# Layer 1's fast weights as one written-out program, with the next chunk's scores and exponentials made inside the present chunk

## The chip, the cores and the metric

The kernel runs on one core of a Trainium2 chip. The metric is the device time of one execution in microseconds; times given for a kernel are medians of several executions.

## The reference, cut to what matters

The whole program is a network of four layers, each with an attention part `s`, an expert part `g`, and `x = x + s * silu(g)`. Only the attention part of layer 1 is touched. It is a recurrence over chunks of 64 tokens with two matrices for each of 16 heads that are learned on the way:

```
def step(carry, xs):
    W_in, W_out = carry
    qi, ki, vi, li, lo, wi, wo = xs
    p_q = softmax(einsum('bnhd,bDhd->bnhD', qi, W_in))
    o = einsum('bnhD,bDhd->bnhd', p_q, W_out)
    p = softmax(einsum('bnhd,bDhd->bnhD', ki, W_in))
    grad_out = einsum('bnhD,bnhd->bDhd', -p, vi)
    a = einsum('bDhd,bnhd->bnhD', W_out, vi)
    s = sum(p * a, axis=-1, keepdims=True)
    g_z = -(p * a - p * s)
    grad_in = einsum('bnhd,bnhD->bDhd', ki, g_z)
    W_in = wi * W_in - li * grad_in
    W_out = wo * W_out - lo * grad_out
    return ((W_in, W_out), o)
```

`q` and `k` are SiLU of projections of the normalised input, `v` is a projection without it, `li`, `lo` and `wi`, `wo` are rates and decays for each chunk and head. The outputs `o` of all heads are projected by `Wo`. The scores of a chunk need the `W_in` that the chunk before it has left; nothing after the last chunk reads the two matrices.

## The kernel before, in words

The program goes through its stages in order. `layer1_attention` loads weights, makes rates and decays (`chunk_rates`) and the expert routing, and then calls `fast_weights`, whose stage begins and ends with a barrier of all engines.

There are two batches of 1024 tokens, so 16 chunks (`NC`) of 64 tokens, and 8 pairs of heads (`HP`) in two groups `g` of four. Both batches and both heads of a pair lie side by side, so that most tiles have 128 partitions. For each chunk these steps are done:

- The projections `qk` (four pieces `qk0` to `qk3`, two head pairs each) and `v` (two pieces), and their copies by ScalarE, with SiLU for q and k.
- The turned (token by token) forms `kt` and `vt` of k and v, two pieces each: four transposes by TensorE, then one read by VectorE that multiplies by the rate (L2688).
- For each group: scores (TensorE, L2565, into the PSUM tile `ps_z[g]`, `l_z` in the profile), maximum (L2714), subtraction (L2715), exponential (ScalarE, L2672), sum, reciprocal, product (L2719 to L2721) on VectorE.
- `pt`, the transposes of k's probabilities, with the copy `ptok`, and `ot`, the output `o` with the copy `oT`.
- The slopes `a` (TensorE, L2591, again into `ps_z[g]`), and four VectorE instructions on them (L2729 to L2732).
- `grad_out` into `ps_g` (L2607, L2610) and `grad_in` into `ps_z[g]` (L2622).
- The decays on GpSimd (POOL, L2769) of `win`, `wout` and `woutT` (`l_wout_t`, the same matrix turned), two instructions each, and the updates on VectorE (L2739, L2741, L2748).
- `y`, the projection by `Wo` (L2536).

All projections, transposes, outputs and `y` go through two PSUM banks `ps_m` (`l_m`) in turn: each may be written when the reader of the tile before last has finished. This list is called `chunk`, and its order, written by hand in the code of each engine, sets what waits for what. The engines run `Fori` loops of `NC // 2` passes with two chunks in each (even and odd buffers of `qk`, `vT`, `ktok`, `vtok`), so waits compare a semaphore with a value that is worked out in a register. While chunk c is worked on, the projections and turned tiles of c+1 are made, with `% NC` in the last, whose tiles nobody uses. The scores of a group of c+1 wait for that group's input update; in the order of VectorE all of the softmax of a chunk is ahead of its slopes.

`Lanes` and `Chain` (used by other stages already) are as follows: each engine's program is a Python generator that yields a due time before each piece of work, and `Lanes.run` merges the programs of an engine by due time. Due times set the order of an engine's instructions and nothing else. `Chain` counts dependent instructions of one engine, and `settle` waits for the last of them.

Of the kernel before, what the change touches and what calls it, by code (L numbers as in the profile page):

```python
# [10 lines left out]
F32 = mybir.dt.float32  # L11
# [5 lines left out]
P = 128  # L17
# [2394 lines left out]
CH = 64  # L2412
# [5 lines left out]
def fast_weights(nc, tag, xn, wqk, wv, wo, win0, wout0, woutT0, decay_in, decay_out, rate_in, rate_out, y, ident):  # L2418

    with nc.cleanup_on_exit(), ExitStack() as ctx:
        sb = lambda name, shape, dt=F32: ctx.enter_context(nc.sbuf_tensor(f"{tag}_{name}", shape, dt))
        sem = lambda name: nc.alloc_semaphore(f"{tag}_{name}")
        win, wout, woutT = (win0, wout0, woutT0)
        qk = [sb(f"qk{i}", [P, HP, 2, 2, CH]) for i in range(2)]  # L2430
        vT = [sb(f"vT{i}", [P, HP, 2, CH]) for i in range(2)]
        ktok = [sb(f"ktok{i}", [P, HP, 2, F]) for i in range(2)]
        vtok = [sb(f"vtok{i}", [P, HP, 2, F]) for i in range(2)]
        prob = [sb(f"prob{g}", [P, 4, 2, 2, CH]) for g in range(2)]
        mx = [sb(f"mx{g}", [P, 16]) for g in range(2)]
        sm = [sb(f"sm{g}", [P, 16]) for g in range(2)]
        ptok = [sb(f"ptok{g}", [P, 4, 2, F]) for g in range(2)]
        pa = [sb(f"pa{g}", [P, 4, 2, F]) for g in range(2)]
        ssum = [sb(f"ssum{g}", [P, 2, 4]) for g in range(2)]
        oT = [sb(f"oT{g}", [P, 4, 2, CH]) for g in range(2)]  # L2440
        ps_z = [ctx.enter_context(nc.psum_tensor(f"{tag}_z{g}", [P, 2, 512], F32)) for g in range(2)]
        ps_g = ctx.enter_context(nc.psum_tensor(f"{tag}_g", [P, 2, 512], F32))
        ps_m = [ctx.enter_context(nc.psum_tensor(f"{tag}_m{g}", [P, 512], F32)) for g in range(2)]
        z_ready, a_ready, go_ready, gi_ready = sem("z_ready"), sem("a_ready"), sem("go_ready"), sem("gi_ready")
        misc_ready = sem("misc_ready")
        act_free = sem("act_free")
        ve_free = sem("ve_free")
        shifted = sem("shifted")
        exp_done = sem("exp_done")
        normed = sem("normed")  # L2450
        gz_done = sem("gz_done")
        win_new, wout_new = sem("win_new"), sem("wout_new")
# [1355 lines left out]
```

## Time and profile before

| | us |
|---|---|
| median of 3 runs | 2707.0 (2702.2 to 2726.41) |
| profiled execution, its own time | 2711.72 |
| its span | 2709.9 |
| TensorE, VectorE, ScalarE, GpSimd busy | 2209.6, 1643.0, 1065.0, 539.6 |

PE is TensorE's matmul, PEld its weight loads, DVE VectorE, ACT ScalarE, POOL GpSimd. Busy time is a sum over the whole program. A timeline row gives start, length, engine, line, operation, tiles, a count where like instructions are merged, and in brackets how long the engine was idle before it and what ended that. A matmul of float32 data appears in the profile as two.

### The profile page before, as it was taken

What the parts mean: (1) busy time and instruction counts of PE and PEld (TensorE: products, weight loads), DVE (VectorE), ACT (ScalarE), POOL (GpSimd) and SP (SyncE); (2) the same over time, 40 slices, a digit from 0 to 9 for tenths busy, and PEclk for the clock granted to TensorE, in tenths of its full rate; (3) what the DMA queues carried; (4) which work ended last, traced back from release to release, by engine and by line L of the source; (5) the groups of instructions that cost most, each with busy time, mean ns of one, the idle gap of its engine ahead of it and who ended that gap; (6) DMA issues with size and microseconds to landing.
All of it is one profiled execution on the core that took longest, in us unless ns stands there. A gap on an engine that the chain in (4) does not pass through costs nothing. (4 is left out here: it accounts for less than half of the span.)

```text
span 2709.9 us, 42983 instructions
## 1 busy us (share of the span) xinstructions
PE 2209.6 (82%) x15816; PEld 1064.8 (39%) x15816; DVE 1643.0 (61%) x3519; ACT 1065.0 (39%) x1835; POOL 539.6 (20%) x484
## 2 busy tenths in 40 slices
PE   5788878998478888884556999967999759999998
PEld 3233543443377777773421222232334312222222
DVE  5763743444378887874056666517785557777772
ACT  2244222333133333331322555533222216776776
POOL 0000200000033434434110000000676401111110
PEclk8789888999699999997875787777999859999999
DMA  2420001110300000001212000010000152121110
GB/s 72 102 49 7 2 25 48 70 46 23 78 2 0 0 0 0 0 0 59 87 43 75 19 10 19 1 53 13 16 20 16 38 146 53 48 51 49 48 40 24
DMA packets 64741, 98.39 MB, mean 36 GB/s; under 512 B 15198, under 2 KB 34423, under 8 KB 62647
## 3 DMA queue, kind: packets, MB, share of 16 engines
q1 hardware_dynamic: 59836, 84.99, 11.6%
q0 software_dynamic: 1952, 6.83, 0.7%
q10 hardware_dynamic: 2816, 4.80, 0.5%
q8 instruction: 79, 1.29, 0.2%
q14 instruction: 58, 0.48, 0.1%
HBM read 74.20 MB, written 22.00 MB: 35 GB/s over the span
## 5 line engine op out<-in xcount | busy, mean ns | idle before, releaser
L1765 DVE TENSOR_REDUCE l3a_mpart<-l_bank 128x1 f32<-128x512 f32 x512 | 328.6, 685 | 113.7 <-PE l_bank L1676 110.9
L1875 ACT ACTIVATE l_scratch<-l_bank 128x512 f32<-128x512 f32 x512 | 284.0, 597 | 136.3 <-PE l_bank L1815 136.3
L1875 ACT ACTIVATE f_scratch<-f_bank 128x512 f32<-128x512 f32 (+3 forms) x384 | 164.6, 491 | 160.5 <-PE f_bank L1827 111.9
L1676 PE MATMUL l_bank<-l3a_kst,l3a_qst 48*128 48x512 bf16 x512 | 165.3, 405 | 28.9 <-DMA l3a_kst<-k_parts 25.5
L1796 PE MATMUL l_bank<-l_scratch,l_v 128*32 128x512 f32 (+2 forms) x1600 | 180.8, 524 | 1.9 <-ACT l0a_o_sb L1861 1.8
L1815 PE MATMUL l_bank<-l3a_qst,l3a_kst 50*128 50x512 bf16 x512 | 164.2, 387 | 14.5 <-ACT l_scratch L1875 12.0
L828 DVE TENSOR_TENSOR f_hidden<-f_hidden,f_gate 128x512 f32<-128x512 f32 x128 | 88.6, 693 | 143.9 <-ACT f_hidden L805 143.9
L2359 POOL TENSOR_TENSOR mixer_out<-mixer_out,f_gate 128x512 f32<-128x512 f32 x64 | 80.9, 1264 | 447.2 <-ACT mixer_out L2349 447.2
L1761 DVE CUSTOM_DVE_ANT_0 f2a_masked_out<-f_bank,const_mask_row 128x128 f32<-128x128 f32 (+3 forms) x256 | 113.5, 486 | 57.0 <-PE f_bank L1676 57.0
L805 ACT ACTIVATE f_hidden<-f_psh,f_w 128x512 f32<-128x512 f32 x128 | 88.0, 687 | 151.6 <-PE f_psh L783 151.6
L1676 PE MATMUL f_bank<-f2a_kst,f2a_qst 48*128 48x512 bf16 (+3 forms) x384 | 109.0, 414 | 29.4 <-DMA f2a_kst<-k_parts 20.0
L783 PE MATMUL f_psh<-normed,f_w 128*128 128x512 f32 x256 | 131.8, 602 | 0.0
L1815 PE MATMUL f_bank<-f2a_qst,f2a_kst 50*128 50x512 bf16 (+3 forms) x384 | 118.6, 398 | 13.8 <-ACT f_scratch L1875 10.2
L789 PE MATMUL f_pso<-f_hidden,f_w 128*128 128x512 f32 x256 | 129.8, 594 | 0.0
L1676 PEld LDWEIGHTS l_bank<-l3a_kst,l3a_qst 48*128 48x128 bf16 x512 | 31.1, 95 | 223.2 <-DVE l3a_mpart L1765 180.5
L1765 DVE TENSOR_REDUCE f2a_mpart<-f_bank 128x1 f32<-128x512 f32 x128 | 83.6, 686 | 51.9 <-PE f_bank L1676 51.7
L1761 DVE CUSTOM_DVE_ANT_0 l0a_masked_out<-l_bank,const_mask_qk 128x256 f32<-128x256 f32 (+1 forms) x256 | 88.1, 402 | 41.3 <-PE l_bank L1676 40.4
L2852 POOL TENSOR_TENSOR l_acc<-l_acc,l_wv 128x512 f32<-128x512 f32 x72 | 98.6, 1374 | 44.9 <-DVE l_wv L3061 43.9
L2769 POOL TENSOR_TENSOR l_win<-l_win,l_decay_in 64x512 f32<-64x512 f32 x64 | 66.4, 1038 | 200.1 <-PE l_z L2565 198.2
L1796 PE MATMUL f_bank<-f_scratch,f_v 128*32 128x512 f32 (+3 forms) x768 | 104.7, 625 | 0.0
L1871 ACT ACTIVATE l_scratch<-l_wide 128x1024 f32<-128x1024 f32 (+1 forms) x72 | 63.5, 882 | 95.7 <-PE l_wide L1824 95.3
L2769 POOL TENSOR_TENSOR l_wout<-l_wout,l_decay_out 64x512 f32<-64x512 f32 x64 | 66.5, 1039 | 119.6 <-PE l_z L2591 116.8
(544 smaller groups left out, 4432.4 us busy)
## 6 DMA issues: line engine op xcount, KB each, us to landing
f_gate<-gate_rows SPq DMA_DIRECT2D x64, 256.0 KB, 3.9
f_gate<-gate_rows SPq DMA_DIRECT2D x8, 1024.0 KB, 7.6
f_w<-in_f_w_dram SPq DMA_DIRECT2D x16, 256.0 KB, 2.9
f2m_gate<-gate_rows SPq DMA_DIRECT2D x16, 256.0 KB, 3.2
q_slices<-l0q_part SPq DMA_DIRECT2D x24, 128.0 KB
k_parts<-l0k_part SPq DMA_DIRECT2D x12, 256.0 KB, 3.9
l0a_qst<-q_slices SPq DMA_DIRECT2D x16, 192.0 KB, 4.5
l0a_kst<-k_parts SPq DMA_DIRECT2D x16, 192.0 KB, 4.8
```

The costliest lines, as they stand in the source:

```text
L783: mm = pe.matmul(ps_h[(k % ring) * kinds + m][:, :], w1[u][:, m * F + c * P:m * F + (c + 1) * P], xn[:, s * SL:(s + 1) * SL], start=True, ...
L789: pe.matmul(ps_o[s][:, :], w2[u][:, c * P:(c + 1) * P], hidden[:, (k - lag) % ring, :], start=False, stop=False, skip_group_check=True).th ...
L805: ac.activation(out, src, act, bias=w1[u][:, F + c:F + c + 1], scale=act_scale).then_inc(act_done, 1)
L828: ve.tensor_tensor(part, part, gate[u][:, s * SL:(s + 1) * SL], ALU.mult).then_inc(gated, 1)
L1676: mm = pe.matmul(bank[:, col:col + nk], qst[u % SLOTS][half, s, p, q4 * P:(q4 + 1) * P], kst[u % SLOTS][half, 0 if shared_keys else p, k0: ...
L1761: ins = ve.tensor_tensor_reduce(masked_out[i % 2][:, col:col + nk], bank[:, col:col + nk], kit.mask_row[:, 4 * P - nk:4 * P] if mode == "c ...
L1765: ins = ve.tensor_reduce(mpart[n % 2][:, c, part:part + 1], bank[:, 0:nk], AX.X, ALU.max)
L1796: mm = pe.matmul(ps_o[32 * j:32 * j + 32, off:off + w], v9[:, at:at + 32], prob[g % ring][:, r, p, c0:c0 + w], start=k == 0, stop=g + 1 == ...
L1815: mm = pe.matmul(bank, kst[u % SLOTS][half, 0 if shared_keys else p, kt * P:(kt + 1) * P], qst[u % SLOTS][half, s, p, off:off + w], start= ...
L1875: ac.activation(prob[g % ring][:, 1 - i % 2, i // 2, c0:c0 + w], st[e % nst][:, c0:c0 + w], ACT.Exp, scale=scale).then_inc(probs_ready, 1)
L2769: ins = po.tensor_tensor(v, v, k.unsqueeze(2).broadcast_to([64, 8, F]), ALU.mult)
L2852: po.tensor_tensor(acc[i % 2][:, :], acc[i % 2][:, :], wv[k % 4][:, :], ALU.add).then_inc(added, 1)
```

## The change

`fast_weights` is written anew with the same arithmetic on the same tiles. Its loops over chunks become a plain Python loop that writes out all 16 chunks, with constants in every wait. Four tables, `PE_AT`, `ACT_AT`, `DVE_AT` and `POOL_AT`, give each piece of a chunk a due time within a period of 26, and `chunk_of` says for which chunk a piece is made: those in `AHEAD` (scores `z`, projections, turned tiles, maximum, subtraction and exponential) for the next one, `y` for the one before, all others for the present one.

- The scores, maxima, subtractions and exponentials of chunk c+1 stand inside chunk c. For group 0 they follow `grad_in` and the input update of group 0; for group 1 the last projection `qk3` stands ahead of them.
- The slopes wait for the subtraction (which empties `ps_z[g]`), no longer for the normalised probabilities, and stand ahead of `pt` and `ot` on TensorE.
- The decays of `woutT` wait for the slopes' matmuls, those of `wout` for the output matmuls, with a semaphore each; before, both came in turn after the slopes.
- The updates of `win` of both groups come ahead of those of `wout`; the second output update stands behind the first group's subtraction and `kt0`.
- The last chunk has no slopes, gradients, updates or decays, and no projections for a chunk after it.

```
+AHEAD = ("z", "qk", "v", "kt", "vt", "max", "sub", "exp")
+LEARNING = ("a", "go", "gi", "pt", "slope", "in", "out")
...
+    def chunk_of(c, n):
+        what = n.rstrip("0123")
+        if what in AHEAD:
+            c += 1
+            return c if c < NC and (c + 1 < NC or what not in ("kt", "vt")) else None
+        if what == "y":
+            return c - 1 if c else None
+        return None if c + 1 == NC and what in LEARNING else c
...
+        def scores(c, g):
+            if c:
+                pe.wait_ge(win_new, 2 * c - 1 + g)
+            pe.wait_ge(*has_read((c, f"qk{2 * g + 1}")))
...
+        def slopes(c, g):
+            pe.wait_ge(shifted, 2 * c + g + 1)
+            pe.wait_ge(*has_read((c, f"v{g}")))
+            if c:
+                pe.wait_ge(wout_new, 2 * c - 1 + g)
...
+        for c in range(NC):
+            for n in PE_AT:
+                of = chunk_of(c, n)
+                if of is None:
+                    continue
+                yield at(PE_AT, c, n)
+                if n[:-1] in steps:
+                    steps[n[:-1]](of, int(n[-1]))
+                else:
+                    misc(of, n)
...
+        def shift(c, g):
+            chain.settle(ve)
+            ve.tensor_tensor(segments(prob[g]), ps_z[g][:, :, :].rearrange("p k (s n) -> p (k s) n", n=CH),
+                             mx[g][:, :].unsqueeze(2).broadcast_to([P, 16, CH]), ALU.subtract).then_inc(shifted, 1)
...
-                        for g in range(2):
-                            po.wait_ge(z_ready, it * 4 + (2 * cc + g + 1))
-                            decay(win, g, decay_in, c).then_inc(win_decayed, 1)
-                        for g in range(2):
-                            po.wait_ge(a_ready, it * 4 + (2 * cc + g + 1))
-                            decay(wout, g, decay_out, c).then_inc(wout_decayed, 1)
-                            decay(woutT, g, decay_out, c).then_inc(wout_decayed, 1)
...
+                elif n[:-1] == "turned":
+                    po.wait_ge(a_ready, 2 * c + g + 1)
+                    decay(woutT, g, decay_out, c).then_inc(turned_decayed, 1)
+                else:
+                    po.wait_ge(misc_ready, number[(c, f"ot{g}")] + 1)
+                    decay(wout, g, decay_out, c).then_inc(wout_decayed, 1)
```

VectorE from one chunk to the next, before: the end of a chunk (reads of `vt`, updates) and the start of the next. The numbers behind tile names are groups or buffers; `l1_m0` and `l1_m1` are the two banks.

```order
L2754 REGISTER_ALU
L2688 REGISTER_ALU
L2688 TENSOR_TENSOR l1_vtok1<-l1_m1,l1_rate_out 128x512
L2748 TENSOR_TENSOR l1_win<-l1_z0,l1_win 64x2x4x64 x2
L2736 REGISTER_ALU
L2739 TENSOR_TENSOR l1_wout<-l1_g,l1_wout 64x2x4x64 x2
L2741 TENSOR_TENSOR l1_wout_t<-l1_g,l1_wout_t 128x2x4x64
L2748 TENSOR_TENSOR l1_win<-l1_z1,l1_win 64x2x4x64 x2
L2712 REGISTER_ALU
L2714 TENSOR_REDUCE l1_mx0<-l1_z0 128x16
L2706 REGISTER_ALU
L2715 TENSOR_TENSOR l1_prob0<-l1_z0,l1_mx0 128x1024
```

VectorE at the same place after the change.

```order
L2696 TENSOR_TENSOR l1_wout<-l1_g,l1_wout 64x2x4x64 x2
L2698 TENSOR_TENSOR l1_wout_t<-l1_g,l1_wout_t 128x2x4x64
L2653 TENSOR_REDUCE l1_mx0<-l1_z0 128x16
L2657 TENSOR_TENSOR l1_prob0<-l1_z0,l1_mx0 128x1024
L2648 TENSOR_TENSOR l1_ktok1<-l1_m0,l1_rate_in 128x512
L2696 TENSOR_TENSOR l1_wout<-l1_g,l1_wout 64x2x4x64 x2
L2698 TENSOR_TENSOR l1_wout_t<-l1_g,l1_wout_t 128x2x4x64
L2653 TENSOR_REDUCE l1_mx1<-l1_z1 128x16
L2657 TENSOR_TENSOR l1_prob1<-l1_z1,l1_mx1 128x1024
L2648 TENSOR_TENSOR l1_ktok1<-l1_m1,l1_rate_in 128x512
L2648 TENSOR_TENSOR l1_vtok1<-l1_m0,l1_rate_out 128x512
L2648 TENSOR_TENSOR l1_vtok1<-l1_m1,l1_rate_out 128x512
```

All updates lay ahead of the first maximum, and the reads of turned tiles ahead of the updates. Now the reads stand behind the subtractions, one between the two groups, and the second output update lies between the groups.

TensorE before, from the last matmuls of `grad_out` to the scores of the next chunk.

```order
L2610 MATMUL l1_g<-l1_ptok1,l1_vtok0 64x64 x2
L2486 REGISTER_ALU
L2513 MATMUL l1_m1<-const_ident,l1_vT1 128x128 x4
L2486 REGISTER_ALU
L2536 MATMUL l1_m0<-l1_oT0,l1_wo 128x128 x4
L2536 MATMUL l1_m0<-l1_oT1,l1_wo 128x128 x4
L2622 MATMUL l1_z1<-l1_pa1,l1_ktok0 64x64 x16
L2561 REGISTER_ALU
L2565 MATMUL l1_z0<-l1_qk1,l1_win 128x2x64 x8
L2559 REGISTER_ALU
L2565 MATMUL l1_z1<-l1_qk1,l1_win 128x2x64 x8
```

TensorE after the change, from the last projection of the next chunk to the slopes of that chunk.

```order
L2559 MATMUL l1_g<-l1_ptok1,l1_vtok1 64x64 x2
L2492 MATMUL l1_m1<-normed,l1_wqk 128x128 x4
L2530 MATMUL l1_z1<-l1_qk0,l1_win 128x2x64 x8
L2501 MATMUL l1_m0<-const_ident,l1_qk0 128x128 x4
L2505 MATMUL l1_m1<-const_ident,l1_vT0 128x128 x4
L2505 MATMUL l1_m0<-const_ident,l1_vT0 128x128 x4
L2521 MATMUL l1_m1<-l1_oT0,l1_wo 128x128 x4
L2521 MATMUL l1_m1<-l1_oT1,l1_wo 128x128 x4
L2543 MATMUL l1_z0<-l1_wout_t,l1_vT0 64x64 x16
L2496 MATMUL l1_m0<-normed,l1_wv 128x128 x4
L2543 MATMUL l1_z1<-l1_wout_t,l1_vT0 64x64 x16
L2496 MATMUL l1_m1<-normed,l1_wv 128x128 x4
```

The scores of the second group followed those of the first, at the chunk's start. Now they stand behind `qk3`, which uses the bank `l1_m1`; the same bank held the transposes of `kt0` two bank uses earlier (the banks change parts from chunk to chunk, so that above VectorE reads `kt0` of another chunk from `l1_m0`), and the two matmul runs of the slopes stand ahead of the transposes of the probabilities.

## Rows read from the trace of the kernel before

**Rows 1.** The page, part 1: busy us (share of the span) and instructions.

```profile
PE 2209.6 (82%) x15816; PEld 1064.8 (39%) x15816; DVE 1643.0 (61%) x3519; ACT 1065.0 (39%) x1835; POOL 539.6 (20%) x484
```

**Rows 2.** Windows, core 0: us; PE, PEld, DVE, ACT, POOL busy; clock, DMA, GB/s.

```profile
758.00:1252.50 494.50, 406.12 (x6532) 368.29 (x6530) 400.68 (x514) 167.10 (x239) 212.94 (x192) 0.95 0.00 0
...
300.00:360.00 60.00, 57.37 (x1108) 40.59 (x1101) 49.72 (x123) 12.82 (x29) 10.41 (x10) 0.99 0.01 3
```

**Rows 3.** Waits of the stage (755 to 1255): us in total, times, longest.

```profile
DVE l_pa L2729 <- PE l_z L2591: 50.7, 32, 3.0
...
DVE l_vtok L2688 <- PE l_m L2513: 32.9, 32, 2.3
```

**Rows 4.** Timeline of DVE: first-group maxima of chunks 0, 3, 4, 15; last update.

```profile
760.22 1.22 DVE L2714 TENSOR_REDUCE l_mx<-l_z 128x16 f32<-128x1024 f32 x1 [1.10 <-PE l_z L2565]
...
852.99 1.22 DVE L2714 TENSOR_REDUCE l_mx<-l_z 128x16 f32<-128x1024 f32 x1
...
882.48 1.22 DVE L2714 TENSOR_REDUCE l_mx<-l_z 128x16 f32<-128x1024 f32 x1
...
1221.33 1.22 DVE L2714 TENSOR_REDUCE l_mx<-l_z 128x16 f32<-128x1024 f32 x1
...
1250.84 1.38 DVE L2748 TENSOR_TENSOR l_win<-l_z,l_win 64x512 f32<-64x512 f32 x2
```

**Rows 5.** Timeline of DVE: start us, us, engine, line, operation, [idle before].

```profile
787.79 1.39 DVE L2739 TENSOR_TENSOR l_wout<-l_g,l_wout 64x512 f32<-64x512 f32 x2
...
789.80 1.38 DVE L2748 TENSOR_TENSOR l_win<-l_z,l_win 64x512 f32<-64x512 f32 x2
...
791.21 1.22 DVE L2714 TENSOR_REDUCE l_mx<-l_z 128x16 f32<-128x1024 f32 x1
...
792.47 1.22 DVE L2715 TENSOR_TENSOR l_prob<-l_z,l_mx 128x1024 f32<-128x1024 f32 x1
...
796.00 1.21 DVE L2719 TENSOR_REDUCE l_sm<-l_prob 128x16 f32<-128x1024 f32 x1
...
798.68 1.21 DVE L2719 TENSOR_REDUCE l_sm<-l_prob 128x16 f32<-128x1024 f32 x1
...
802.47 0.69 DVE L2729 TENSOR_TENSOR l_pa<-l_z,l_ptok 128x512 f32<-128x512 f32 x1 [1.04 <-PE l_z L2591]
...
804.64 0.69 DVE L2732 TENSOR_TENSOR l_pa<-l_pa,l_ptok 128x512 f32<-128x512 f32 x1
```

**Rows 6.** Timeline: durations of a read, transposes, a projection, its copy, and scores.

```profile
873.80 1.28 DVE L2688 TENSOR_TENSOR l_ktok<-l_m,l_rate_in 128x512 f32<-128x512 f32 x2
...
870.71 0.66 PE L2513 MATMUL l_m<-const_ident,l_qk 128*128 128x128 f32 x4
...
987.01 1.16 PE L2501 MATMUL l_m<-normed,l_wqk 128*128 x8
...
988.21 0.60 ACT L2642 ACTIVATE l_qk<-l_m 128x512 f32<-128x512 f32 x1 [1.12 <-PE l_m L2501]
...
1002.54 2.02 PE L2565 MATMUL l_z<-l_qk,l_win 128*128 128x128 f32 x16 [0.22 <-issue]
```

**Rows 7.** One line's instructions (min/median/max ns), then groups of POOL's decays.

```profile
L2732 DVE TENSOR_TENSOR l_pa<-l_pa,l_ptok x32: 691/692/1007, 773.7 to 1239.2; 128x512 f32<-128x512 f32 x32
...
L2769 POOL TENSOR_TENSOR l_wout_t<-l_wout_t,l_decay_out 64x512 f32<-64x512 f32 x64 | 80.0, 1250 | 4.3
...
L2769 POOL TENSOR_TENSOR l_wout<-l_wout,l_decay_out 64x512 f32<-64x512 f32 x64 | 66.5, 1039 | 119.6 <-PE l_z L2591 116.8
```

**Rows 8.** Timeline of PE behind its wait in chunk 2, and that window.

```profile
843.71 1.11 PE L2513 MATMUL l_m<-const_ident,l_vT 128*128 128x128 f32 x4 [1.97 <-DVE l_ktok L2688]
...
843.60:846.90 3.30, 3.19 (x69) 2.75 (x70) 1.34 (x3) 0.00 (x0) 0.00 (x0) 0.50 0.00 0
```

**Rows 9.** DMA: instruction queue of 300 to 360 us; a small transfer of 700 to 1260.

```profile
q8 instruction: 9, 0.15, 1.0%
...
l_rate_in<-rates SPq DMA_DIRECT2D x2, 64.0 KB, 2.6
```

More of the change, by code:

```diff
@@ L2502, in project_qk @@
                                        wqk[:, w, 2 * i + j, :], tokens(c), start=True, stop=True)
-                return mm
-            def project_v(pe, bank, i, c):
+            elif what == "v":
                 for j in range(4):
-                    mm = pe.matmul(bank[:, j * 128:(j + 1) * 128].rearrange("p (b n) -> p b n", b=2),
-                                   wv[:, 4 * i + j, :], tokens(c), start=True, stop=True)
-                return mm
-            def turn(pe, bank, sources):
-                for j, src in enumerate(sources):
-                    mm = pe.transpose(bank[:, j * 128:(j + 1) * 128], src, ident[:, :])
-                return mm
@@ new lines, in slopes @@
+        def slopes(c, g):
+            pe.wait_ge(shifted, 2 * c + g + 1)
+            pe.wait_ge(*has_read((c, f"v{g}")))
+            if c:
+                pe.wait_ge(wout_new, 2 * c - 1 + g)
+            for j in range(4):
+                for h in range(2):
+                    for b in range(2):
+                        r = slice(64 * h, 64 * h + 64)
+                        mm = pe.matmul(ps_z[g][64 * b:64 * b + 64, h, j * 64:(j + 1) * 64], vT[c % 2][r, 4 * g + j, b, :],
+                                       woutT[r, 4 * g + j, b, :], start=True, stop=True, skip_group_check=True)
+            mm.then_inc(a_ready, 1)
@@ new lines, in grad_in @@
+        def grad_in(c, g):
+            pe.wait_ge(sloped, 2 * c + g + 1)
+            pe.wait_ge(*has_read((c, f"kt{g}")))
+            for j in range(4):
+                for b in range(2):
+                    r = slice(64 * b, 64 * b + 64)
+                    for h in range(2):
+                        mm = pe.matmul(ps_z[g][64 * h:64 * h + 64, b, j * 64:(j + 1) * 64], ktok[c % 2][r, 4 * g + j, h, :], pa[g][r, j, h, :],
+                                       start=True, stop=True, skip_group_check=True)
+            mm.then_inc(gi_ready, 1)
@@ new lines, in _ @@
+        for i, x in enumerate(made[:10]):
+            yield start + 2 * i
+            misc(*x)
+        yield start + 20
+        scores(0, 0)
+        scores(0, 1)
+        steps = dict(z=scores, a=slopes, go=grad_out, gi=grad_in)
+        for c in range(NC):
+            for n in PE_AT:
[7 more added lines that the diff above has]
+                    misc(of, n)
```

515 lines of the change are left out of this document (225 added, 290 removed).

## The prediction

> **What bounds the kernel now.** I read the page first: TensorE (PE) is busy for 82% of the span [rows 1], but that is an average over stages, so I turned to the windows of the one stage that changes, 758 to 1252.5 us [rows 2]. There PE is busy for 406.1 of 494.5 us (82%), VectorE (DVE) for 400.7 (81%) and the granted clock is 0.95. Neither engine is full, so the stage is bound by waits between them. The waits of DVE name them: 50.7 us for the 32 products of the slopes and 32.9 us for the 32 turned values [rows 3]. That is 83.6 us in 16 chunks, 5.2 us each.
>
> Next comes the length of a chunk, from the maxima that begin one [rows 4]: chunk 0 at 760.22, chunk 15 at 1221.33, so 461.1/15 = 30.74 us; the stage ends at 1252.22 (1250.84 + 1.38), 492.0 us after the first maximum. What DVE itself needs in a chunk comes from start to start in its timeline [rows 5]: maxima and subtractions of both groups 4.79 (791.21 to 796.00); sum, reciprocal and product 2.68 a group (796.00 to 798.68), 5.36; slopes 2.17 to the fourth instruction and some 0.63 for that one, 5.6 for two; an output update 2.01 (787.79 to 789.80), 4.02; an input update 1.41 (789.80 to 791.21), 2.82; four reads of turned tiles at 0.6 (two take 1.28 [rows 6]), 2.4. The sum is 25.0 us. So 5.7 of the 30.74 us are DVE waiting, and 25.0 is the floor under any order of this work.
>
> **What the change removes.** (a) The two waits of 5.2 us a chunk. Scores, maxima and exponentials of chunk c+1 lie inside chunk c, and the slopes' matmuls are ahead of the probabilities' transposes in PE's order, so ps_z holds the slopes' input when DVE has normalised. What is late then is PE's transpose of the second group's probabilities; the copy of the first (0.60 on ScalarE) ends while DVE normalises the second group (2.68). I cost this wait at nothing, up to 1.6 us if PE is behind: its chain from the turned values to the next scores is some 17 us without a pause. (b) In the last chunk no learning. (c) Register arithmetic and branches: DVE and PE wait on constants. The engines' work runs from start to start with 0.04 us or less between dependent instructions already, so nothing on DVE (791.21 + 1.22 to 792.47 [rows 5]). On PE the removed steps show no row of their own, so I leave them at nothing; a gain there would end in a wait for DVE. ScalarE keeps its two table loads, POOL its 12 decays.
>
> **What it adds.** (d) A wait before the second group's maxima. Only two PSUM banks carry projections and transposes; the fourth q/k projection needs the bank of the keys' first transpose, which DVE reads behind the first subtraction, and the second group's scores need that projection. From the first maximum: 1.26 to the subtraction, 1.14 on to the read (it starts 0.08 before the subtraction's 1.22 are over), read 0.69, projection 1.16 [rows 6], ScalarE 0.60, scores 2.02, and 0.2 for four hand-overs: 7.1 us. Meanwhile DVE does maximum, subtraction, read and the output update, 1.26 + 1.14 + 0.6 + 2.01 = 5.0. The wait is 2.0 us a chunk (2.1 with the rounding, I take 2.0). Behind it stand maximum, subtraction and all three other reads, and PE waits for those.
> (e) A wait before the last read of turned values. Its transposes need the bank freed by the read behind the second subtraction: 0.69 + 0.66 of transposes [rows 6] + 0.17, against two reads of 0.6: 0.3 us.
> (f) POOL's decays now run beside DVE's normalisation; before, POOL spent 116.8 us waiting for the slopes' matmuls, which lie behind it [rows 7]. The product of the slopes with both inputs in SBUF took 0.69 us in the median and 1.01 at most [rows 7], the long ones while POOL was decaying, and POOL's decay of the turned weights has a mean of 1250 ns against 1039 for the same shape elsewhere. So the two take turns. The product of probabilities with its reciprocals (1.22) has both inputs in SBUF too, and no row shows it beside POOL. Bounds: 0 and one decay (1.04) for each of the four such products, 4.2 us. Nearest row: 0.3 for one of two. I take 0.5 a chunk.
> The Trainium skill (SBUF — State Buffer, the section with the single rule on port contention) says that a VectorE instruction with two SBUF inputs and a GpSimd instruction that reads SBUF hold one port pair in turn, each for its whole length. The rows of the slopes' product agree. By that rule alone the upper bound stands if POOL is always met at a start, and the time would be 52 us more; by the rows, 0.5 a chunk.
> (g) PE's clock. Before, PE waits 1.97 us for the read of the keys, and the next 3.3 us run at 0.50, which is 1.2 GHz [rows 8]; the four transposes after the wait take 1.11 us where four others take 0.66 [rows 6, 8]. This happens in some chunks. A chunk without it is 29.49 us long (852.99 to 882.48) against the mean of 30.74 [rows 4], so it costs 1.2 us on average. After, PE pauses once for the second maximum, subtraction and read, less its own two transposes: 1.26 + 1.14 + 0.69 - 0.8 = 2.3 us, longer than 1.97. Bounds: nothing, or 1.65 us (half of 3.3) a chunk. PE's slack afterwards is small. I take 0.7.
>
> **The sum.** One chunk: 25.0 + 2.0 + 0.3 + 0.5 + 0.7 = 28.5 us. From maximum 0 to maximum 1 it is less, since nothing of (d), no reads and only one output update lie there: 25.0 - 2.4 - 2.0 + 0.5 = 21.1. From maximum 15 to the end: maximum and subtraction 2.4, output update 2.0, wait 1.1 (projection and scores less that update), maximum and subtraction 2.4, normalisation 5.4, output matmuls 2.0, copy 0.6, last product 2.0, copy 0.3: with hand-overs 18.4, where before stood 30.9. Together 21.1 + 14 x 28.5 + 18.4 = 438.5 against 492.0: 53.5 us less. The lead before the first maximum and the stages around it keep their instructions. The profiled execution took 2711.7 us (span 2709.9), so 2658.2 by its own time; the median of the runs is 4.7 lower, 2707.0, so I predict 2653.5.
>
> **Rivals.** All move with 14 chunks.
> A. The new waits don't show: scores and projections are quicker than I chain them, or PE gets there early. For it: PE's weight loads take 368.3/16 = 23.0 us a chunk [rows 2], so PE is not full at 25.5. Against: (d) is a chain over four engines with no slack in it. A chunk is then 25.0 + 0.5 = 25.5, 42 us less than the forecast: 2611.
> B. Clock and port both at their dear end: 1.65 for (g), 1.2 for (f), and 0.7 in which PE is behind with the probabilities. For it: PE's pause grows and everything after it is one chain. A chunk is 25.0 + 2.3 + 1.65 + 1.2 + 0.7 = 30.9, 33 us more than the forecast: 2687, less than 1% below before.
> C. Slower: code supply on PE. Before, the code is a loop over two chunks; written out, 13062 PE instructions in 16 chunks [rows 2] are 816 a chunk. The unrolled stretch at 300 to 360 us fetched nine blocks in 60 us for 2209 PE instructions [rows 2, 9], so 245 each and 3.3 blocks a chunk. If each cost what the nearest small transfer takes to land, 2.6 us [rows 9], 8.6 us a chunk come on top, over 15 chunks 129: 2783. It turns slower beyond 53.5/15/3.3 = 1.1 us a block. Against: in that stretch PE stayed busy for 57.4 of 60 us at 1108 matmuls, 18 a us; the changed stage needs 408 in 28.5 us, 14 a us.
> The Trainium skill (Runtime: NRT & Kernel Launch, Instruction fetch mechanics) says that a sequencer fetches the next block while it runs the present one, and that a taken branch breaks this. By that rule C costs nothing; the stretch at 300 us agrees.
> D. The change doesn't do what it says, as the next chunk's scores come no earlier in PE's order. The order rows speak against it.
>
> **How the numbers follow.** Forecast 0.68 (a chunk of 27.5 to 29.5 us, 2640 to 2668); A 0.12; B 0.15; C 0.03; D 0.02. The range leaves out the outer parts of A and all of C and D, and takes in B: 2625 to 2688. A measurement of this kernel can tell about 1% from no change, here 27 us: faster below 2680, slower above 2734. Faster: forecast and A, and a third of B, 0.85; same: the rest of B and D, 0.12; slower: C, 0.03.
>
> **What would show it.** In the profile after: 15 distances between first-group maxima, the first near 21 and the rest near 28.5; DVE's idle time moved from the slopes to the second maximum (2.0 us, 14 times); a wait of 0.3 at the last read; products of probabilities longer than 1.22 where POOL decays; one pause of PE of about 2.3 us a chunk, with the clock at 0.5 behind it in some; about 50 more instruction blocks. The prediction is wrong if a chunk is under 27 or over 30 us, if DVE still waits for the slopes, or if PE shows pauses that nothing released.

## The result and the profile after

| | before | after |
|---|---|---|
| median of 17 runs each on one chip, us | 2726.34 (2699.25 to 2740.51) | 2681.51 (2669.89 to 2701.96) |
| ratio after/before | | 0.9866, 95% interval 0.9836 to 0.9895 |
| profiled execution, us | 2711.7 | 2681.5 |

The changed kernel is faster by 1.3% (1.05 to 1.64%), some 36 us. The ratio is that of the mean times, without the one run of before (2740.51) in which the core was in its slower state; the two medians alone would give 0.9836. The forecast was 53.5 us less, at 2653.5. 2681.5 lies inside the range, near its upper end, and above the 2680 that the prediction had set as the bound of "faster". The two profiled executions differ by 30.2 us.

First, the beginnings of the chunks in the timeline of VectorE after, which answer to [rows 4]: the first group's maxima of chunks 0, 1, 7 to 9 and 15, with the waits that lie between. The last row is ScalarE's copy of the last `y`, which ends the stage.

```profile
759.97 1.23 DVE L2653 TENSOR_REDUCE l_mx<-l_z 128x16 f32<-128x1024 f32 x1 [1.09 <-PE l_z L2530]
...
781.05 1.22 DVE L2653 TENSOR_REDUCE l_mx<-l_z 128x16 f32<-128x1024 f32 x1
...
926.95 1.21 DVE L2653 TENSOR_REDUCE l_mx<-l_z 128x16 f32<-128x1024 f32 x1
...
934.08 1.23 DVE L2653 TENSOR_REDUCE l_mx<-l_z 128x16 f32<-128x1024 f32 x1 [2.05 <-PE l_z L2530]
...
944.51 0.69 DVE L2674 TENSOR_TENSOR l_pa<-l_z,l_ptok 128x512 f32<-128x512 f32 x1 [0.16 <-ACT l_ptok L2605]
...
954.92 1.22 DVE L2653 TENSOR_REDUCE l_mx<-l_z 128x16 f32<-128x1024 f32 x1
...
962.04 1.23 DVE L2653 TENSOR_REDUCE l_mx<-l_z 128x16 f32<-128x1024 f32 x1 [2.05 <-PE l_z L2530]
...
974.00 0.69 DVE L2674 TENSOR_TENSOR l_pa<-l_z,l_ptok 128x512 f32<-128x512 f32 x1 [1.99 <-ACT l_ptok L2605]
...
984.41 1.21 DVE L2653 TENSOR_REDUCE l_mx<-l_z 128x16 f32<-128x1024 f32 x1
...
1193.68 1.22 DVE L2653 TENSOR_REDUCE l_mx<-l_z 128x16 f32<-128x1024 f32 x1
...
1215.61 0.28 ACT L2609 ACTIVATE mixer_out<-l_m 128x128 f32<-128x128 f32 x1 [3.94 <-PE l_m L2521]
```

The first distance is 21.08 us (forecast 21.1). The other fourteen are 29.47, 27.97, 30.97, 27.96, 29.53, 27.97, 29.49, 27.96, 30.81, 31.05, 31.02, 29.48, 27.97 and 30.98, mean 29.47 (forecast 28.5). The last part, from 1193.68 to 1215.89, is 22.2 us (forecast 18.4). The stage is 455.9 us long from the first maximum, against 492.0 before [rows 4]: 36.1 less, where 53.5 were forecast.

The distances fall on steps: 27.97, 1.5 more, and 3.0 more. The pair in the rows shows one step. The chunk from 926.95 to 954.92 and the one from 954.92 to 984.41 both wait 2.05 us for the second maximum; they differ in the wait at the first product of the slopes, which is one for ScalarE's copy of the probabilities, 0.16 against 1.99. Such a wait of 1.78 or more comes eight times in the fourteen, 0.16 or 0.17 five times and 0.70 once. The wait for the second maximum is 2.05 nine times and 3.32 to 3.68 five times. The waits of the stage (750 to 1230; us in total, times, longest), to compare with [rows 3]:

```profile
DVE l_mx L2653 <- PE l_z L2530: 38.2, 16, 3.7
...
PE l_m L2505 <- DVE l_ktok L2648: 31.4, 15, 2.3
DVE l_pa L2674 <- ACT l_ptok L2605: 16.1, 14, 2.0
...
PE l_m L2492 <- DVE l_ktok L2648: 11.8, 14, 0.9
PE l_z L2530 <- ACT l_qk L2601: 11.7, 15, 0.8
...
DVE l_vtok L2648 <- PE l_m L2505: 2.8, 15, 0.6
```

VectorE's 50.7 us at the slopes have become 16.1, its 32.9 for the turned values 2.8, and 38.2 have come for the maxima. PE has three pauses of more than half a microsecond in a chunk: 2.30 us ahead of the second transposes of the values, 0.83 ahead of the fourth q/k projection and 0.78 ahead of the second scores. What makes the difference between the two kinds of chunk in the pair stands behind the long one. Timeline of PE there, in the same two chunks, and the last chunk's matmuls; then windows over these stretches (clock in the third number from the end):

```profile
937.21 0.65 PE L2505 MATMUL l_m<-const_ident,l_vT 128*128 128x128 f32 x4 [2.30 <-DVE l_ktok L2648]
937.81 2.05 PE L2521 MATMUL l_m<-l_oT,l_wo 128*128 128x128 f32 x16
939.79 0.69 PE L2543 MATMUL l_z<-l_wout_t,l_vT 64*64 64x64 f32 x32
...
965.18 0.66 PE L2505 MATMUL l_m<-const_ident,l_vT 128*128 128x128 f32 x4 [2.30 <-DVE l_ktok L2648]
965.78 2.94 PE L2521 MATMUL l_m<-l_oT,l_wo 128*128 128x128 f32 x16
968.65 1.13 PE L2543 MATMUL l_z<-l_wout_t,l_vT 64*64 64x64 f32 x32
...
1204.72 6.32 PE L2516 MATMUL l_m<-l_prob,l_wout 128*128 128x64 f32 x32 [3.50 <-issue]
...
1211.82 3.75 PE L2521 MATMUL l_m<-l_oT,l_wo 128*128 128x128 f32 x16 [0.78 <-ACT l_oT L2607]
```

```profile
937.80:940.90 3.10, 3.10 (x53) 2.90 (x53) 2.92 (x4) 0.28 (x1) 0.30 (x1) 1.00 0.02 5
965.80:969.10 3.30, 3.30 (x33) 3.08 (x36) 3.16 (x4) 0.28 (x1) 0.00 (x0) 0.64 0.00 0
1204.70:1211.10 6.40, 6.32 (x32) 6.10 (x32) 2.52 (x3) 0.62 (x2) 0.00 (x0) 0.58 0.00 0
1211.80:1215.60 3.80, 3.75 (x16) 3.48 (x16) 0.00 (x0) 0.00 (x0) 0.00 (x0) 0.50 0.00 0
```

The pause is 2.30 us both times. Behind the first the granted clock stays at 1.00; behind the second it falls, the product by `Wo` takes 2.94 instead of 2.05 and the slopes' matmuls 1.13 instead of 0.69. PE is 1.5 us late, and VectorE gets the probabilities' copy 1.8 us late. In the last chunk all 48 recorded matmuls in these rows run near or at the lower level (1.2 GHz).

The longer waits for the second maximum come from the two short pauses. In the five chunks that have one, the second scores behind these pauses are slow. One of the five, with the granted clock at 0.58 from 1017.4 to 1020.8:

```profile
1017.43 3.29 PE L2530 MATMUL l_z<-l_qk,l_win 128*128 128x128 f32 x16 [0.78 <-ACT l_qk L2601]
...
1020.76 1.23 DVE L2653 TENSOR_REDUCE l_mx<-l_z 128x16 f32<-128x1024 f32 x1 [3.32 <-PE l_z L2530]
```

In the other chunks these scores take 2.02 us. Over the 14 chunks the slopes' wait is 13.8 us longer than at full clock and the second maximum's 7.1.

The remaining terms: the products of probabilities (all of them in the stage), the turned decays of POOL, and the instruction queue from 760 to 1180.

```profile
L2666 DVE TENSOR_TENSOR l_prob<-l_prob,l_mx 128x1024 f32<-128x1024 f32 x32 | 45.0, 1406 | 1.1
```

```profile
L2727 POOL TENSOR_TENSOR l_wout_t<-l_wout_t,l_decay_out 64x512 f32<-64x512 f32 x60 | 78.1, 1302 | 77.4 <-PE l_z L2543 74.5
```

```profile
q8 instruction: 46, 0.75, 0.8%
```

### The profile page after: what moved, and what is told of

Read it like the earlier page. It is cut to its first block and busy times, and to the rows that moved or that the text cites. A ratio compares the mean times of both kernels' runs of the same rounds, so it can differ in the third digit from the quotient of the medians.

```text
span 2679.6 us, 41229 instructions
## 1 busy us (share of the span) xinstructions
PE 2198.6 (82%) x15472; PEld 1058.0 (39%) x15472; DVE 1626.1 (61%) x3493; ACT 1061.6 (40%) x1826; POOL 529.4 (20%) x472
## 5 line engine op out<-in xcount | busy, mean ns | idle before, releaser
L1765 DVE TENSOR_REDUCE f2a_mpart<-f_bank 128x1 f32<-128x512 f32 x128 | 83.6, 685 | 47.3 <-PE f_bank L1676 47.0
L2727 POOL TENSOR_TENSOR l_wout_t<-l_wout_t,l_decay_out 64x512 f32<-64x512 f32 x60 | 78.1, 1302 | 77.4 <-PE l_z L2543 74.5
L3112 POOL TENSOR_TENSOR f2m_hidden<-f2m_hidden,f2m_gate 128x512 f32<-128x512 f32 x48 | 69.9, 1456 | 99.8 <-DVE f2m_hidden L3102 99.8
```

What stands on the lines that cost most here:

```text
L1765: ins = ve.tensor_reduce(mpart[n % 2][:, c, part:part + 1], bank[:, 0:nk], AX.X, ALU.max)
```

## The experiments

In each, the distances are those between first-group maxima, and "last part" is from the last of them to the end of the last copy of `y`. All ratios are to the kernel before. Distances, waits and clocks come from one profiled execution of each kernel.

**1. Fill PE's long pause.** The changed kernel with eight matmuls whose result nobody reads, in the pause behind the second scores.

```
+        def fill(g, n):
+            for _ in range(n):
+                pe.matmul(ps_z[g][:, 1, 384:512], wqk[:, 0, 0, :], wqk[:, 0, 1, :], start=True, stop=True, skip_group_check=True)
...
+                if n == "vt1":
+                    pe.wait_ge(shifted, 2 * of + 1)
+                    fill(0, 8)
```

> Eight extra 128x128 projections, written to columns of the first scores tile that nobody reads, fill TensorE's pause ahead of the last turned values (2.3 us a chunk). They leave out nothing. Theory (the forecast's clock term of 0.7 us a chunk was too small: TensorE falls to 1.2 GHz behind this pause and its following work is one chain): the clock stays at 1.00 there, the wait of the slopes for the copied probabilities falls from 16.1 us in all to near 0, the chunks of 29.5 us become 28.0, those of 31.0 at least 29.5, so the 14 later distances sum to 392 to 402 instead of 412.6; time 11 to 21 us under the changed kernel's. Rival (TensorE's work between the turned values and the scores is simply longer than DVE's at full clock): 1.9 us more work a chunk changes nothing or makes chunks longer; distances stay at 29.5 or more.

Measured: 2664.74, ratio 0.9801 (0.9755 to 0.9847). Of fourteen distances ten are 27.96 to 28.07, the others 29.46, 29.52, 29.59 and 29.19. The slopes' wait is down to 0.16 a chunk, while the one for the maxima is still 3.3 to 3.7 us in the four longer chunks:

```profile
DVE l_mx L2660 <- PE l_z L2530: 35.7, 15, 3.7
DVE l_pa L2681 <- ACT l_ptok L2612: 2.3, 14, 0.2
```

More work for PE made the stage 14.4 us shorter (441.5 against 455.9). The clock of the stage rose from 0.94 to 0.97, so it is the clock and not the amount of work.

**2. Fill the short pauses too.** Three more fillers ahead of the fourth q/k projection and three ahead of the second scores.

```
+                if n in ("qk3", "z1"):
+                    fill(1, 3)
```

> As f1_fill_turned, and three more such projections ahead of the last q/k projection and three ahead of the second group's scores, where TensorE pauses 0.8 us each. Theory: all chunks 28.0 us (392 for 14), mean clock of the stage 1.00, about 20 us under the changed kernel's time. Second theory (these two short pauses never cost clock): the same time as f1_fill_turned within 2 us. Rival (the extra work lies on the chain from the first scores to the second): chunks 0.5 to 1.4 us longer than in f1_fill_turned.

Measured: 2657.27, ratio 0.9775 (0.973 to 0.9821). All fourteen distances are 27.96 to 28.07, and the window from 765 to 1180 has the full clock:

```profile
765.00:1180.00 415.00, 398.57 (x6438) 368.30 (x6441) 372.41 (x475) 158.23 (x222) 207.46 (x180) 1.00 0.01 2
```

So the clock cost 14 x 1.5 = 21 us, of which the long pause had some 15 (experiment 1) and the two short ones the other 6. A chunk at full clock takes 27.97.

**3. Written out, in the old order.** The new code with due times that restore the order of before, exponentials and `y` inside their own chunk (TensorE's table shown, the others likewise).

```
-PE_AT = dict(y=0, a0=0.8, v0=1.8, a1=2.8, v1=3.8, pt0=4.8, qk0=5.4, pt1=7.4, go0=8, qk1=9.2, gi0=10.3, ot0=11, gi1=13.2, ot1=13.9, z0=15.9,
-             kt0=17.9, qk2=18.5, go1=19.6, qk3=20.8, z1=22, kt1=24, vt0=24.6, vt1=25.2)
+PE_AT = dict(v0=0.5, v1=1.5, qk0=2.5, qk1=3.5, pt0=4.5, ot0=5.5, a0=6.5, qk2=7.5, pt1=8.5, ot1=9.5, a1=10.5, qk3=11.5, go0=12.5, kt0=13.5, gi0=14.5, kt1=15.5, vt0=16.5, go1=17.5, vt1=18.5, y=19.5, gi1=20.5, z0=21.5, z1=22.5)
...
-AHEAD = ("z", "qk", "v", "kt", "vt", "max", "sub", "exp")
+AHEAD = ("z", "qk", "v", "kt", "vt", "max", "sub")
```

> The written-out program with due times that give every engine the order of the kernel before (scores, maxima and subtractions at the end of a chunk's table, which is where the next chunk began, exponentials in the next chunk); constants in the waits and the short last chunk stay. Theory (writing out and constants bring nothing per chunk, the order brings all): chunks 30.7 us on average as before, last chunk about 22 instead of 30.9, so 9 to 13 us under the kernel before, ratio about 0.996. Rival (register steps and branches cost TensorE time in the loops): chunks of 30.0 us or less, 20 us or more under the kernel before, ratio 0.992 or less, and the new order is worth that much less.

Measured: 2713.01, ratio 0.9965 (0.9931 to 1.0). The mean distance is 30.92 (before 30.74), and the two waits of before are back:

```profile
DVE l_pa L2664 <- PE l_z L2540: 39.3, 30, 3.2
DVE l_vtok L2638 <- PE l_m L2502: 31.7, 28, 2.3
```

The last part is 19.6 us long where before had 30.9 to its last update. So dropping the loop, its registers and branches brought nothing in a chunk. The short last part gave 11.3 us and the slightly longer chunks took 2.6 of it, which makes a stage of 483.3 us against 492.0; the new order brought the other 27.4 to 455.9. One thing stays open: the granted clock of the stage was 0.92 here and 0.95 before, so what the written-out waits would be worth at the same clock is not shown.

**4. Fillers in the kernel before.** Seven of the same matmuls in its PE pause ahead of the values' first transposes, in each of the two chunks of a loop pass.

```
                         misc("kt", 1)
+                        for _ in range(7):
+                            pe.matmul(ps_z[0][:, 1, 384:512], wqk[:, 0, 0, :], wqk[:, 0, 1, :], start=True, stop=True, skip_group_check=True)
                         misc("vt", 0)
```

> The kernel before with seven extra projections in TensorE's pause ahead of the first turned values (1.97 us), written to unread columns of the first scores tile. Theory (that pause costs the clock and with it 1.25 us in the mean chunk): all chunks 29.5 us, 18 to 20 us under the kernel before, ratio about 0.993. Rival (the chunks of 30.8 and 32 us have another cause): the distances stay spread from 29.5 to 32, time the same or longer.

Measured: 2752.03, ratio 1.0141 (1.0085 to 1.0197), slower, with distances of 29.50 to 35.54. Neither theory had this. Waits of PE, then the instruction queue from 760 to 1262:

```profile
PE l_z L2565 <- DVE l_win L2750: 32.1, 13, 4.1
...
PE l_z L2565 <- issue: 4.2, 1, 4.2
```

```profile
q8 instruction: 66, 1.08, 0.9%
```

The same wait was 17.0 us in 15 and 1.3 at the longest in the kernel before, and the queue had 6 packets there from 760 to 1222. The two experiments after this one take it apart.

**5. The same number of instructions, two columns each.** The seven fillers write 2 columns and not 128.

```
                         for _ in range(7):
-                            pe.matmul(ps_z[0][:, 1, 384:512], wqk[:, 0, 0, :], wqk[:, 0, 1, :], start=True, stop=True, skip_group_check=True)
+                            pe.matmul(ps_z[0][:, 1, 510:512], wqk[:, 0, 0, :], wqk[:, 0:2, 1:2, :].rearrange("p w a n -> p (w a) n")[:, :, 0:1], start=True, stop=True, skip_group_check=True)
```

> The kernel before with the same seven extra projections as b1_before_fill at the same place, but of 2 columns each: as much code, hardly any work. Theory (b1 lost 32 us because its loop body outgrew what TensorE keeps of its code: instruction fetches in the stage rose from 6 to 55, with pauses of 3.8 us at the start of each pass): fetches again 50 or more, pauses of 3 to 4 us ahead of the first scores of every even chunk, time 25 to 40 us above the kernel before. Rival (b1 lost the time by the extra work itself): fetches stay near 6 and the time within 5 us of the kernel before.

Measured: 2752.31, ratio 1.0134 (1.0068 to 1.0201), distances 29.51 to 36.30, 66 packets in the instruction queue, and the waits again:

```profile
PE l_z L2565 <- DVE l_win L2750: 28.7, 13, 3.9
...
PE l_z L2565 <- issue: 8.4, 2, 4.3
```

The loss goes with the number of instructions and not with the number of columns that they write.

**6. Fewer and wider.** Four fillers of 256 columns at the same place.

```
+                        for _ in range(4):
+                            pe.matmul(ps_z[0][:, 1, 256:512], wqk[:, 0, 0, :], wqk[:, 0:2, 1:2, :].rearrange("p w a n -> p (w a) n")[:, :, 0:128], start=True, stop=True, skip_group_check=True)
```

> The kernel before with its 1.97 us pause filled by four extra projections of 256 columns: about the same work as in b1_before_fill with four sevenths of the code. If the code still fits (instruction fetches near 6), the clock theory expects chunks of 29.5 us throughout and 15 to 19 us under the kernel before. If it does not (fetches of 50), the run tells nothing on the clock and repeats b3_before_longer_code.

Measured: 2725.29, ratio 1.0004 (0.9963 to 1.0046), 15 packets. Seven distances are 29.50 to 29.52, six are 31.91, and two 37.22 and 34.80. The two long ones apart, the stalls are gone, and still nothing is won. In a chunk of 31.91 the clock now falls at another place, behind the pause (up to 1.8 us) ahead of the first probabilities' transposes; timeline of PE and a window of it:

```profile
798.45 2.90 PE L2531 MATMUL l_m<-l_prob,l_wout 128*128 128x64 f32 x16
...
802.34 2.07 PE L2501 MATMUL l_m<-normed,l_wqk 128*128 x8
```

```profile
800.00:803.30 3.30, 3.30 (x43) 3.06 (x43) 0.86 (x3) 0.60 (x1) 0.70 (x1) 0.50 0.00 0
```

The outputs take 2.90 us, and the projection 2.07 where [rows 6] had 1.16. The kernel before has a second pause, and filling one leaves the other.

**7. The keys' first tile later.** The changed kernel with `kt0` transposed behind the second scores and read behind the second subtraction, so that the fourth projection no longer waits for that read.

```
-             kt0=17.9, qk2=18.5, go1=19.6, qk3=20.8, z1=22, kt1=24, vt0=24.6, vt1=25.2)
+             qk2=18.5, go1=19.6, qk3=20.8, z1=22, kt0=23.9, kt1=24, vt0=24.6, vt1=25.2)
...
-DVE_AT = dict(norm0=2, norm1=4.6, slope0=7.4, slope1=10.2, in0=13, in1=14.4, out0=15.8, max0=17.9, sub0=19.1, kt0=20.3, out1=21, max1=23.2,
-              sub1=24.4, kt1=25.4, vt0=25.6, vt1=25.9)
+DVE_AT = dict(norm0=2, norm1=4.6, slope0=7.4, slope1=10.2, in0=13, in1=14.4, out0=15.8, max0=17.9, sub0=19.1, out1=21, max1=23.2,
+              sub1=24.4, kt0=25.3, kt1=25.4, vt0=25.6, vt1=25.9)
```

> Only the due times of the first turned keys change: their transposes stand behind the second group's scores and their read behind the second subtraction, so that the last q/k projection no longer waits for a read by DVE. Theory (term d of the forecast, 2.0 us a chunk of waiting before the second maximum): the wait shrinks by the read (0.6) and the hand-over with the projection's wait (0.8), to about 1.3 us; full-clock chunks become 27.1 to 27.3 us instead of 27.97 and the time falls by 10 to 12 us, less what the clock takes behind TensorE's pause, which stays. Rival (the wait is set by TensorE's own work between the two scores, whatever the bank): chunks stay at 27.97 and more.

Measured: 2669.39, ratio 0.9811 (0.9764 to 0.9858). Nine of the fourteen distances are 27.40 to 27.47; the others, 28.54 to 29.15, are again behind a fall of the clock. The wait for the maxima:

```profile
DVE l_mx L2653 <- PE l_z L2530: 19.3, 15, 1.3
```

It is 1.3 instead of 2.05 a chunk, and a full-clock chunk 0.5 us shorter. So the chain of (d) goes through that read; of the 0.74 us that this wait lost, 0.25 came back at the slopes (0.41 for 0.16). PE no longer pauses ahead of the fourth projection, and in none of the fourteen chunks was the wait for the second maximum lengthened.

**8. Decays away from the normalisation.** POOL's turned decays also wait for the second product of probabilities.

```
                     po.wait_ge(a_ready, 2 * c + g + 1)
+                    po.wait_ge(normed, 2 * c + 2)
```

> GpSimd's decays of the turned weights also wait until both groups' probabilities are normalised, so they no longer run beside the products of probabilities. Theory (term f: products take 1.41 us in the mean instead of 1.22 because of those decays): that mean falls to 1.22 and DVE gains 0.4 us a chunk, 5 us in all; the slopes' products (0.69) may grow by up to 0.3 in return. Rival (the lengthening is not GpSimd's): the mean stays at 1.41.

Measured: 2683.93, ratio 0.9855 (0.9802 to 0.9908). The products of probabilities and POOL's turned decays:

```profile
L2666 DVE TENSOR_TENSOR l_prob<-l_prob,l_mx 128x1024 f32<-128x1024 f32 x32 | 39.2, 1225 | 1.1
```

```profile
L2727 POOL TENSOR_TENSOR l_wout_t<-l_wout_t,l_decay_out 64x512 f32<-64x512 f32 x60 | 63.0, 1050 | 120.0 <-DVE l_prob L2666 117.1
```

Both lost their extra length (1406 and 1302 ns), so the two engines do hold each other up. It brought no time; the stage was 470.3 us long. The chunk that begins at 784.41 shows why, as its clock was 1.00 throughout and it still took 28.47 us instead of 27.97:

```profile
801.96 0.69 DVE L2674 TENSOR_TENSOR l_pa<-l_z,l_ptok 128x512 f32<-128x512 f32 x1 [0.57 <-ACT l_ptok L2605]
...
804.13 1.21 DVE L2680 TENSOR_TENSOR l_pa<-l_pa,l_ptok 128x512 f32<-128x512 f32 x1
```

VectorE is done with the products 0.4 us earlier, and waits 0.57 instead of 0.16 us for the probabilities' copy: with these decays out of the way it is PE and ScalarE that end last there. The decays now meet the slopes' last product, which takes 1.21 us instead of 0.69 (1282 ns at most). The other distances are 29.56 to 31.61, and the clock of the stage was 0.91 where the changed kernel had 0.94. Why PE stood more at the lower level I did not settle.

**9. Fillers in the last chunk.** Experiment 2, with 56 fillers ahead of the last outputs and 12 ahead of the last `y`.

```
+                if n == "ot0" and of == NC - 1:
+                    pe.wait_ge(shifted, 2 * of + 1)
+                    fill(0, 56)
```

> The fillers of f2_fill_all, and two more in the last chunk: 56 projections of 128 columns (56 x 0.053 = 3.0 us at full clock) in the 3.51 us that PE stood idle before the outputs of chunk 15, and 12 before its output projection. Clock theory (the last chunk's excess over the forecast, 22.2 against 18.4, is PE at 1.2 GHz after that pause): the outputs' two sets of 16 take about 2.0 to 2.3 us each and not 2.2 and 3.7, the output projection 1.95 and not 3.76, so that from the last first-group maximum to the end of the stage there are 18.5 to 19 us; all chunks 27.96 to 28.1 as in f2_fill_all; the run 3 to 4 us under f2_fill_all, about 2653. Rival (the last chunk is bound by VectorE and ScalarE, or the fillers delay the outputs): 22 us remain, 2657 or more.

Measured: 2674.46, ratio 0.9839 (0.9817 to 0.9861); the distances stay at 27.96 to 28.07 but the last part is 29.1 us. My expectation had the filler's size wrong. A filler shows as two recorded matmuls, and sixteen recorded ones take 1.95 us where they fill a chunk's pause, so one filler costs 0.244 and not 0.053; the 56 took 12.7 us in a pause of 3.5. What was behind them shows the mechanism nonetheless:

```profile
1198.54 3.68 PE L2516 MATMUL l_m<-l_prob,l_wout 128*128 128x64 f32 x32
...
1204.79 1.95 PE L2521 MATMUL l_m<-l_oT,l_wo 128*128 128x128 f32 x16
```

Outputs and `y` took 3.68 and 1.95 where the changed kernel had 6.32 and 3.75.

**10 and 11. Both ideas together.** The order of experiment 7 with eight fillers in the long pause and two ahead of each of `qk3` and `z1`; then the same with the tail of experiment 9.

> The order of k1_keys_later with fillers: 8 in PE's pause behind the second scores, 2 ahead of each of the two short ones. In k1_keys_later 9 of the 13 later chunks took 27.40 to 27.47 and the others 28.5 to 29.2. Clock theory: with the pause filled all take 27.4 to 27.5, 14 x 27.47 = 384.6 where f2_fill_all has 14 x 28.0 = 391.5; the run about 2650 (f2_fill_all 2657). Rival (the 28.5 to 29.2 chunks are VectorE's port or a code fetch and not the clock): distances as in k1_keys_later, mean 27.97, and nothing gained over it.

> Both: the order of k1_keys_later, the fillers of c1_keys_fill and those of f3_fill_tail in the last chunk. If gains add, chunks of 27.47 and a last part of 18.5 to 19: stage from first maximum to end 21.1 + 384.6 + 18.8 = 424.5 us against 455.9 in the changed kernel, so the run 2681.5 - 31 = 2650, 2646 to 2656 with the scatter of a run. Rival (what fillers take from PE's time delays the scores that VectorE waits for): chunks over 28 and 2657 or more.

Measured: 2661.14, ratio 0.9787 (0.9759 to 0.9814), and 2670.23, ratio 0.9823 (0.98 to 0.9847). All distances of both are 27.82 to 28.02: the clock held, but 0.45 us over the 27.47 of experiment 7. In this order PE has no pause ahead of `qk3`, so the fillers there were work on the path. The second has a last part of 28.9 us, as experiment 9 had.

**12. Only where PE stands still.** The order of experiment 7, eight fillers in the long pause, and twelve ahead of the last outputs.

```
+                if n == "ot0" and of == NC - 1:
+                    pe.wait_ge(shifted, 2 * of + 1)
+                    fill(0, 12)
+                if n == "vt0":
+                    pe.wait_ge(shifted, 2 * of + 1)
+                    fill(0, 8)
```

> The order of k1_keys_later with 8 fillers in the one long pause only (ahead of the values' transposes), none beside the projections, and 12 ahead of the last chunk's outputs: a filler of 128 columns is two recorded instructions and takes 0.244 us (1.95 us for 16 in c1_keys_fill), so 8 fill 1.95 of the 2.30 us pause and 12 fill 2.9 of the 3.51. Clock theory: all chunks take 27.4 to 27.5 (c1_keys_fill 27.92, of which 0.5 was its two fillers ahead of the last projections, where PE had no pause), and from the last first-group maximum to the end of the stage 18.5 to 19.5 us (changed kernel 22.2); stage 21.1 + 384.6 + 19 = 424.7 against 455.9, the run about 2650. Rival 1: chunks over 27.8, so the 0.45 was not the two fillers. Rival 2: the last part stays at 22 or more, so it is not the clock.

Measured: 2659.34, ratio 0.9782 (0.974 to 0.9825). All fourteen distances are 27.36 to 27.58. The last part is 20.3 us where experiment 7 had 22.2: the outputs run at full clock (1.00 from 1183.0 to 1187.8), `y` does not (0.55), behind two short pauses.

```profile
1183.09 1.97 PE L2516 MATMUL l_m<-l_prob,l_wout 128*128 128x64 f32 x16 [0.83 <-issue]
1185.77 1.97 PE L2516 MATMUL l_m<-l_prob,l_wout 128*128 128x64 f32 x16 [0.71 <-ACT l_oT L2617]
1188.52 3.55 PE L2521 MATMUL l_m<-l_oT,l_wo 128*128 128x128 f32 x16 [0.78 <-ACT l_oT L2617]
```

The 0.78 us pause ahead of the second scores is not filled here, and the clock held in all fourteen chunks. The stage is 425.9 us from the first maximum, the shortest of all kernels run, 30 less than in the changed kernel. In whole runs it can't be told from experiment 2 (0.9775): the unchanged program behind the stage took 1454 us in the profile of that one and 1467 in this one, and between 1447 and 1467 over all fourteen profiles.

## Why the prediction was right or wrong

Two terms of the sum were too small: the clock, (g), and the last part. The direction, what bounds the stage, and the range held; the size of the gain did not: 53.5 us were forecast for the stage and 36.1 came. The 17.4 between them are made up as follows.

- **(g), the clock: 0.7 us a chunk forecast, 1.5 measured**, 14 x 0.8 = 11.2 us. Two steps of this term failed. The first is the count of pauses. I expected "one pause of PE", but in the chain of (d) PE also stands 0.83 us for the read and 0.78 us for ScalarE's copy, and I gave these two no price in clock. Behind them the clock fell in five chunks: the wait for the second maximum became some 3.5 us for 2.05, 7.1 us in all, 0.5 a chunk. The second is the size of the rest. The long pause was forecast right (2.3, measured 2.30), and so was that it is longer than the 1.97 of before; I then took a middle value because "PE's slack afterwards is small" seemed to leave some. It leaves none where it matters: behind that pause the wait at the slopes became 1.8 us for 0.17 in eight chunks, 13.8 us in all, 1.0 a chunk. Experiment 1 removes this part, experiment 2 both. A longer pause on a tighter chain was no reason for less than the 1.2 us that the kernel before already paid.
- **The last part: 18.4 forecast, 22.2 measured**, 3.8 us. All its terms were taken at full clock (2.0 for outputs, 2.0 for `y`), behind a stretch in which PE has nothing to do. The pause is 3.50 us long, longer than the one in a chunk. With the outputs at full clock it is 20.3 (experiment 12); `y` at 1.95 for 3.55 would make it 18.7, which is an estimate that no run reached.
- **A chunk at full clock: 27.8 forecast (28.5 less 0.7), 27.97 measured**, 14 x 0.17 = 2.4 us. Small terms of both signs make it up, by the chunk from 926.95: the wait at the slopes in (a), costed at nothing, is 0.16, (d) is 0.05 more, (e) 0.15 and (f) 0.1 less, and VectorE's own work some 0.2 more than 25.0. The 1.6 that I allowed for "if PE is behind" was right in size (1.8), but I named it as a bound and did not see that a fall of the clock is exactly what puts PE behind: it was the same event as (g).

Two of the prediction's own signs of being wrong came. VectorE still waits at the slopes, in eight chunks for 1.8 us, and five of the fourteen distances are over 30 us (30.81 to 31.05), though their mean is not.

What held: (a), the 83.6 us of waits that went; of them 18.9 stay (16.1 and 2.8). (b), the short last chunk, and (c), registers and branches at nothing: experiment 3 has both, 483 us of stage and chunks no shorter, though at the lower clock said there. (d), 2.0 us before the second maximum, measured 2.05, and by experiment 7 it hangs on the read that I named. (e), 0.3, measured 0.15 to 0.2. (f), 0.5, measured 2 x (1406 - 1225) ns = 0.36, of which experiment 8 could win nothing, as the wait at the slopes takes its place; the slopes' last product never was over 0.693 us in the changed kernel. The rule of the Trainium skill (SBUF — State Buffer, the single rule on port contention) is borne out by experiment 8 as to who waits for whom; its upper bound, every decay met at its start, did not come.

The rivals: A (no new waits) is out by the 2.05. B had the right kind of event at nearly the right price for the clock (1.65), and its 30.9 us is the length of the worst chunks; the mean is 29.47, just inside the forecast's own range of 27.5 to 29.5 (2640 to 2668), while the time, 2681.5, is outside of that and nearer to B's 2687. So B deserved more than 0.15. C, code supply, did not come in the changed kernel: 46 packets in the instruction queue from 760 to 1180, 40 more than before where about 50 had been forecast, and chunks of 27.97 through them. By the rule of the Trainium skill (Runtime: NRT & Kernel Launch, Instruction fetch mechanics), that a straight program is fetched ahead and a taken branch breaks this, it should be the loop that is in danger, and experiments 4 and 5 agree: the loop of before lost 1.3 to 1.4% to seven more small matmuls a chunk. D is out: experiment 3 has the old order, and with it the two old waits (39.3 and 31.7 us), which are 16.1 and 2.8 in the changed kernel.

Beyond the stage, the profiled execution has 6 us less gain than the stage (30.2 against 36.1). The program behind it is unchanged, and its length varies by 20 us over the fourteen profiles, so this is scatter. The forecast was built on 2707.0, the median of three runs of before, and against that the changed kernel is 25.5 us faster; the median of 17 runs of before is 19 us higher. The stage in the two profiles (36.1) and the ratio of the runs (36) do not hang on that choice.

## What to carry to other kernels

When waits are taken from an order that neither engine fills, list every pause that remains on TensorE, the short ones in a chain of hand-overs too, and price each with the half-clock stretch behind it, all of it, if a wait of the bounding engine ends on PE's next results. A pause as long as one that already costs is not cheaper in the new order.

Cheap matmuls into unread columns can hold the clock, here for 1.5 us a chunk. They pay only where PE really stands still (experiment 10), and only in code that has room for them (experiments 4 and 5). One pause of several may be worth filling, as in experiment 1, or leave the loss to the next, as in experiment 6, so the trace has to be read again after each. Price the end of a stage by itself, as its pauses are longer than those of a chunk.

## What was not expected of the hardware

- The same pause of 2.30 us is followed by full clock in one chunk and by the lower level in the next. In the first half of the stage chunks of 27.97 us alternate with longer ones.
- Two pauses of 0.83 and 0.78 us, with 1.16 us of projection between them, were followed by the lower level in five of fourteen chunks. With the 0.78 alone, in experiments 7 and 12, it never was.
- A loop whose body holds two chunks lost 1.3 to 1.4% to 14 more matmuls in its body, of 128 or of 2 columns alike. PE then stood up to 4.1 us ahead of the scores, 32.1 us in 13 times, and 66 packets of instructions came where 6 had come. Eight wider matmuls in the body brought 15 packets and two long chunks. That these stalls are instructions on their way is inferred from the packets and from the rows "issue" beside them, as no row of the trace names it.
- The product with both inputs in SBUF is 1225 ns long alone and 1406 on average beside POOL's decays, and POOL's decay 1302 instead of 1050.
